# A perceiver block on one core: the next batch's context renewed in other steps, and ScalarE's seed split by head

## The chip, the cores and the metric

The kernel runs on one core of a Trainium2 chip. The metric is device time in microseconds (us) of one launch. Engines: TensorE (PE; its weight loads are listed apart as PEld), VectorE (DVE), ScalarE (ACT), GpSimd (POOL) and SyncE (SP), which issues the DMAs here. They run side by side and meet only through semaphores.

## The reference

```python
x = x + xattn(layernorm(x), ctx)     # 4 batches, 256 rows, 256 wide; ctx: 4096 keys, 192 wide; 16 heads of 64
x = x + attn(layernorm(x))           # a gated scan over the 256 rows
x = x + ffn(layernorm(x))            # 8 experts, best 2, and a shared part

def xattn(x, ctx):
    q, k, v = heads(x @ Wq), heads(ctx @ Wk), heads(ctx @ Wv)
    return merge(softmax(q @ k.T / 8) @ v) @ Wo + bo
```

The change touches only `xattn`, the first 1763 us or so of the launch.

## The kernel before

**Order of the work.** The heads are taken in pairs (8 pairs for each of 4 batches, 32 in all). Two pairs make a quad; there are 16 quads, four for each batch. A quad has 16 steps `t`, eight for each pair (`s = t % 8`), and one step handles one chunk of 512 keys of the current pair. The third argument group of `quad(it, b, g, last, final)` says whether a quad is the last of its batch and another batch follows (`last`): that is so in quads 3, 7 and 11. In them the context of the next batch must replace the old one in SBUF.

**One step on TensorE** (`scores_of`, `next_guess`, `project`, `weighted_sum`): the scores of this chunk's second half `(t, 1)`; one or two "guesses" (coarse scores of the next pair, from which only the row maxima are taken, L337); the job of this step, a projection of context chunk to keys or values that a later step needs (L308 for keys, L319 for values), with a guess in its middle; the scores of the next chunk's first half `(t+1, 0)`; another guess in some steps; and the sum of values weighted by this chunk's exponentials (L353). The scores are L345. Jobs in `JOBS` order: V K V K V V K K K K K V K V V V for t = 0 to 15. So value jobs stand at t = 0, 2, 4, 5, 11, 13, 14, 15. The guesses before, between and behind are set by `ROUNDS[s]`: round 0, 1 and 2 in s = 1, rounds 7 to 9 in s = 4, rounds 10 and 11 in s = 5, rounds 12 to 14 in s = 6, and so on; a guess `n` waits for the maximum `n-1` (`g_max`), since all use one pair of PSUM banks.

**One step on ScalarE**: the exponential of `(t, 1)` (L613); the seed of the banks for `(t+1, 0)` (L549: ScalarE writes the negated row maximum, `NM`, into two PSUM banks, one for each head, and TensorE's scores are added to it); in key steps two copies of the keys (L540); then, behind a wait that the first bank of the projection has been drained (`wait_drained`), the seed of `banks[0]` for `(t+1, 1)`, since the projection used one of these two banks; and the exponential of `(t+1, 0)`. In step 0 of a pair the seeds are arranged a little differently (L635 is a seed of one head alone, 128x512).

**One step on VectorE**: maxima of the guesses (L688); the drain of the job (L673 copies the two value banks, L669 the rests of the keys); in s = 3 and s = 4 a reciprocal and a product for the pair before (L710, L716); one more maximum in some steps.

**GpSimd** adds each block of exponentials into `acc` (L861 for the first of a pair, L865 for the others).

**The context's renewal.** It comes in four chunks j = 0 to 3, each 128 x 1536 numbers, through a single buffer `craw`. For each, SyncE issues four DMAs into `craw` (`renew(j)`, L172 and L173), ScalarE rounds `craw` into `C[:, 0:3]` (`context_hi`, L537), VectorE writes the rest `craw - C[:, 0:3]` into `C[:, 3:6]` (`context_lo`, L665), and only then may SyncE load the next chunk (`cready`). `REFRESH` says in which step ScalarE does which chunk:

```python
REFRESH = {1: 0, 3: 1, 5: 2, 7: 3}
# ScalarE, at the end of step t          # VectorE, at the end of step t + 1
```

The key jobs of the next batch, at t = 6 to 9 of a last quad, wait for chunks 0 to 3. ScalarE may write chunk j only when the old chunk's projections are over; for j = 3 this takes the value job of step 5.

Of the kernel before, what the change touches and what calls it, by code (L numbers as in the profile page):

```python
# [8 lines left out]
ACT = mybir.ActivationFunctionType  # L9
AX = mybir.AxisListType  # L10

P = 128
# [15 lines left out]
def cross_attention(nc, nb, top, d):  # L28
# [4 lines left out]
    with ctx:  # L33
# [105 lines left out]
        NORMED = [range(RT), range(RT, NR)]  # L139


        REFRESH = {1: 0, 3: 1, 5: 2, 7: 3}

        k_num = lambda it, job: 8 * it + 4 * job[1] + job[2]
        v_num = lambda it, job: 8 * it + job[1]
# [22 lines left out]
        def _(sp):  # L168
# [76 lines left out]
            def quad(it, b, g, last, final):  # L245
                of_next = lambda k: (g * 2 + k) % (HEADS // 2)

                def renew(j):
                    if j > 0:
                        sp.wait_ge(cready, b * 4 + 4 + j)  # L250
                    load_ctx(b + 1, j, craw, craw_in[0])

                if not final:
                    sp.wait_ge(k_ps, 8 * it + 4)
                    load_wk(of_next(2), 0)
                    sp.wait_ge(q_ps, 2 * it + 1)
                    load_wq(of_next(2), 0)
                if last:
                    renew(0)
                if it:  # L260
                    sp.wait_ge(out_ps, 2 * it - 1)
                    load_wo(of_next(0), 0)
                if not final:
                    sp.wait_ge(q_ps, 2 * it + 2)
                    load_wq(of_next(3), 1)
                if last:
                    load_xnT(b + 1)
                    renew(1)
                if not final:
                    sp.wait_ge(k_ps, 8 * it + 8)  # L270
                    load_wk(of_next(3), 1)
                if last:
                    renew(2)
                if not final:
                    sp.wait_ge(v_ps, 8 * it + 8)
                    load_wv((g + 1) % NG)
                if last:
                    renew(3)
                if it:
                    sp.wait_ge(out_ps, 2 * it)  # L280
                    load_wo(of_next(1), 1)
# [236 lines left out]
        def _(act):  # L518
# [20 lines left out]
            def keys_hi(slot, j, side, bank):  # L539
                act.activation(KH[:, slot, j + 4 * side, :], bank, ACT.Copy).then_inc(k_hi, 1)  # L540
# [6 lines left out]
            def seed(first_bank, row):  # L547

                act.activation(ps[:, first_bank:first_bank + 2, :].rearrange("p h (k n) -> p h k n", k=2),  # L549
                               row.unsqueeze(2).to_broadcast([P, 2, 2, ROWS]), ACT.Copy).then_inc(seeded, 1)  # L550

            act.wait_ge(c_in, 80)
            act.activation(wk[:, 0, 0:3, :], raw0k, ACT.Copy).then_inc(whi, 1)
            root(0)
# [44 lines left out]
            def quad(it, b, g, last, final):  # L599
                for t in range(PER):  # L600
                    pi, s = t // NC, t % NC
                    p, T = it * 2 + pi, it * PER + t
                    nslot = 1 - pi
                    more = not (final and pi == 1)
                    job = JOBS[t] if has_job(t, final) else None
                    banks = [score_bank(t, hf) for hf in range(2)]

                    def weights(t, hf):
                        T, bank = it * PER + t, score_bank(t, hf)
                        act.wait_ge(s_ps, 2 * T + hf + 1)  # L610
                        act.wait_ge(pv_done, T + hf + 1)
                        act.wait_ge(acc_done, 2 * T + hf + 1)
                        act.activation(PR[:, pr_slot(t, hf), :, :, :].rearrange("p h k n -> p (h k n)"),  # L613
                                       ps[:, bank:bank + 2, :].rearrange("p h n -> p (h n)"), ACT.Exp).then_inc(p_ready, 1)

                    if t == 0:
                        act.activation(warm[:], zero[:], ACT.Exp)
                    if s == 0:
                        act.wait_ge(nm_ps, p + 1)
                        row = psN.rearrange("p (h n) -> p h n", h=2)  # L620
                        seed(banks[0], row)
                        if has_job(t - 1, final):
                            wait_drained(act, it, t - 1, 0)
                        seed(banks[1], row)
                        weights(t, 0)
                    weights(t, 1)
                    if s == NC - 1 and more:
                        act.wait_ge(m_ready, p + 2)
                        max_diagonals()
                    if s < NC - 1:  # L630
                        act.wait_ge(nm_sb, p + 1)
                        act.wait_ge(p_ready, 2 * T + 2)
                        if s == 0:

                            act.activation(ps[:, banks[1], :].rearrange("p (k n) -> p k n", k=2),  # L635
                                           NM[:, 0:1, :].to_broadcast([P, 2, ROWS]), ACT.Copy).then_inc(seeded, 1)
                        else:
                            seed(banks[1], NM[:, :, :])
                    if job is not None and job[0] == "K":
                        act.wait_ge(k_ps, k_num(it, job) + 1)  # L640
                        for side in range(2):
                            keys_hi(job[1] % 2, job[2], side, [low_bank(t), psB][side])
                    if s < NC - 1:
                        if job is not None and s > 0:
                            wait_drained(act, it, t, 0)
                        act.wait_ge(p_ready, 2 * T + 1)
                        seed(banks[0], NM[:, :, :])
                        weights(t + 1, 0)
                    if last and t in REFRESH:
                        j = REFRESH[t]  # L650
                        act.wait_ge(craw_in[0], 192 + (b * 4 + j + 1) * 64)

                        old_k, old_v = {0: (5, 2), 1: (6, 4), 2: (7, 6), 3: (8, 8)}[j]
                        act.wait_ge(k_ps, 8 * it + old_k)
                        act.wait_ge(v_ps, 8 * it + old_v)
                        context_hi(j, craw[:, :, :])

            loops(quad)

# [2 lines left out]
        def _(dve):  # L662
# [111 lines left out]
            def quad(it, b, g, last, final):  # L774
                for t in range(PER):
                    pi, s = t // NC, t % NC
                    p, T = it * 2 + pi, it * PER + t
                    more = not (final and pi == 1)
                    if s == 0:
                        if p:  # L780
                            dve.wait_ge(pv_done, T + 2)
                            if p > 1:
                                dve.wait_ge(ot_ready, p - 1)
                            copy_o()
                        if more:
                            split_q(1 - pi, p + 1)
                        dve.wait_ge(seeded, 2 * T + 2)
                        dve.tensor_copy(NM[:, :, :].rearrange("p h n -> p (h n)"), psN).then_inc(nm_sb, 1)
                        if p > 1:
                            add_rows((p - 2) // NC, p - 2)  # L790
                        dve.wait_ge(p_ready, 2 * T + 2)
                        dve.wait_ge(nm_sb, p + 1)
                        dve.tensor_copy(ps[:, score_bank(t, 1) + 1, :].rearrange("p (k n) -> p k n", k=2),
                                        NM[:, 1:2, :].to_broadcast([P, 2, ROWS])).then_inc(seeded_h1, 1)
                    if s == 3 and p:
                        copy_l(p)
                    if more:
                        for n in ROUNDS[s][0:3]:
                            if n is not None:
                                chunk_max(p + 1, n)  # L800
                        if s == NC - 1:
                            negate_max(p + 1)
                    if has_job(t, final):
                        drain(it, JOBS[t], [low_bank(t), psB])
                    if s == 3 and p:
                        invert_l(p)
                    if s == 4 and p:
                        divide(p)
                    if more and ROUNDS[s][3] is not None:
                        chunk_max(p + 1, ROUNDS[s][3])  # L810
                    if last and t - 1 in REFRESH:
                        j = REFRESH[t - 1]
                        dve.wait_ge(chi, b * 4 + 4 + j + 1)
                        context_lo(j, craw[:, :, :])

# [1053 lines left out]
```

## Time and profile before

| | |
|---|---|
| Median of 3 runs | 2150.78 us (2148.16 to 2153.15) |
| Profiled execution, its own time | 2152.06 us |
| Its span in the trace | 2150.2 us |
| PE busy | 2024.6 us, 94% of the span |
| DVE, POOL, ACT busy | 67%, 67%, 61% |
| Mean granted TensorE clock | 0.98 |

The time is that of the whole launch, the span that of the instructions in the trace. Shares of busy time are means over stages with different limits; TensorE's matmuls are pipelined and their ends are modelled, so a busy TensorE need not be one at its peak. In the timelines, a time in brackets is how long the engine stood idle before the instruction, with what ended the wait.

### The profile page before, as it was taken

The page shows a single profiled execution, that of the slowest core. Times are in us where ns is not written, and L with a number is a line of the kernel's source. Part 1 is how long each engine was busy: PE and PEld are TensorE (multiplying, and loading weights), DVE is VectorE, ACT ScalarE, POOL GpSimd, SP SyncE. Part 2 cuts the span into 40 slices and gives each one's busy share as a digit, 9 for nine tenths or more (in the row PEclk, how much of TensorE's full clock was granted, in tenths as well). Part 3 has the DMA queues.
Part 4 walks back from the last instruction along what each step waited for, and adds up shares of the span by engine and source line. Part 5 has one row for each costly group of instructions (what it writes and reads, how often), then busy time and mean ns, then how long its engine had stood idle before and what let it go on. Part 6 is the DMA issues. An engine that isn't in the chain of part 4 may idle for free. (4 is left out here: it accounts for less than half of the span.)

```text
span 2150.2 us, 47291 instructions
## 1 busy us (share of the span) xinstructions
PE 2024.6 (94%) x19694; PEld 1487.3 (69%) x19694; DVE 1444.1 (67%) x1819; ACT 1310.3 (61%) x1586; POOL 1439.6 (67%) x685
## 2 busy tenths in 40 slices
PE   5899999999999999999999999999999976779998
PEld 4677777767777777777777776777777743335466
DVE  5666666766666667666666676666666626987757
ACT  4576767676767676767676767676767662021332
POOL 3577777767777777777777777777777773633227
PEclk8999999999999999999999999999999998889999
DMA  8110101110100112101001121001010004003222
GB/s 216 28 26 14 29 20 37 46 45 14 29 19 23 28 29 56 35 14 29 24 19 29 28 59 32 21 21 28 14 28 4 4 4 151 0 14 103 81 61 68
DMA packets 45762, 82.13 MB, mean 38 GB/s; under 512 B 7120, under 2 KB 29008, under 8 KB 44912
## 3 DMA queue, kind: packets, MB, share of 16 engines
q1 hardware_dynamic: 45552, 79.10, 13.1%
q8 instruction: 160, 2.62, 0.5%
q14 instruction: 50, 0.41, 0.1%
HBM read 74.03 MB, written 5.05 MB: 37 GB/s over the span
## 5 line engine op out<-in xcount | busy, mean ns | idle before, releaser
L865 POOL TENSOR_TENSOR acc<-acc,PR 128x1024 f32<-128x1024 f32 x480 | 1154.9, 2406 | 338.7 <-ACT PR L613 297.9
L688 DVE TENSOR_REDUCE amx<-ps 128x2 f32<-128x1024 f32 x512 | 624.9, 1220 | 330.4 <-PE ps L337 330.4
L613 ACT ACTIVATE PR<-ps 128x1024 f32<-128x1024 f32 x512 | 518.5, 1019 | 197.3 <-PE ps L345 192.3
L549 ACT ACTIVATE ps<-NM 128x1024 f32<-128x1024 f32 x416 | 427.2, 1028 | 194.8 <-DVE V L673 151.0
L353 PE MATMUL ps<-PR,V 128*64 128x256 f32 x4096 | 501.4, 386 | 5.8 <-ACT PR L613 5.8
L353 PEld LDWEIGHTS ps<-PR,V 128*64 128x64 f32 x4096 | 271.2, 137 | 169.1 <-issue 26.8
L345 PE MATMUL ps<-qh,KH 64*128 64x256 f32 x2048 | 322.1, 304 | 17.1 <-ACT ps L549 15.0
L319 PE MATMUL ps<-wv,C 64*128 64x256 f32 x4608 | 315.7, 281 | 1.2
L308 PE MATMUL ps<-C,wk 64*128 64x512 f32 x2304 | 310.5, 397 | 5.5 <-DVE C L665 3.9
L319 PEld LDWEIGHTS ps<-wv,C 64*128 64x128 f32 x4608 | 305.8, 187 | 12.1 <-issue 4.0
L345 PE MATMUL ps<-ql,KH 64*128 64x256 f32 x2048 | 298.2, 279 | 0.0
L345 PE MATMUL ps<-qh,KL 64*128 64x256 f32 x2048 | 298.0, 278 | 0.0
L345 PEld LDWEIGHTS ps<-qh,KH 64*128 64x128 f32 x2048 | 202.6, 185 | 110.4 <-issue 105.2
L308 PEld LDWEIGHTS ps<-C,wk 64*128 64x128 f32 x2304 | 222.7, 189 | 41.4 <-issue 8.4
L337 PE MATMUL ps<-KH,qh 64*128 64x512 f32 x1024 | 222.0, 425 | 22.3 <-DVE amx L688 13.6
L669 DVE TENSOR_TENSOR KL<-ps,KH 128x512 fp32r<-128x512 f32 x256 | 164.6, 685 | 89.3 <-ACT KH L540 89.3
L345 PEld LDWEIGHTS ps<-ql,KH 64*128 64x128 f32 x2048 | 203.3, 186 | 4.6
L345 PEld LDWEIGHTS ps<-qh,KL 64*128 64x128 f32 x2048 | 203.0, 186 | 0.0
L673 DVE COPY V<-ps 128x512 f32<-128x512 f32 x248 | 159.2, 684 | 18.9 <-PE ps L319 18.9
L540 ACT ACTIVATE KH<-ps 128x512 fp32r<-128x512 f32 x256 | 138.5, 593 | 50.2 <-PE ps L308 47.5
L1736 POOL TENSOR_TENSOR qm<-M,qr 128x512 f32<-128x512 f32 x64 | 81.6, 1275 | 125.9 <-DVE M L1504 123.7
L337 PEld LDWEIGHTS ps<-KH,qh 64*128 64x128 f32 x1024 | 99.4, 186 | 83.0 <-issue 42.6
(197 smaller groups left out, 1726.1 us busy)
## 6 DMA issues: line engine op xcount, KB each, us to landing
wk<-wk_split SPq DMA_DIRECT2D x62, 192.0 KB, 3.2
wv<-wv_split SPq DMA_DIRECT2D x30, 384.0 KB, 5.2
bc<-wm_rows SPq DMA_DIRECT2D x32, 256.0 KB, 4.2
craw<-in_ctx SPq DMA_DIRECT2D x30, 256.0 KB, 3.8
we<-in_we SPq DMA_DIRECT2D x10, 768.0 KB, 4.4
wq<-in_wq SPq DMA_DIRECT2D x32, 128.0 KB, 3.1
wo<-in_wo SPq DMA_DIRECT2D x64, 64.0 KB, 2.2
craw<-in_ctx SPq DMA_DIRECT2D x30, 128.0 KB, 3.8
```

The source lines that it names most:

```text
L308: mm = pe.matmul(out, wk[half(h), slot, 3 * w + t, :], C[half(h), 3 * c + t, j * CH:j * CH + CH], start=(i == 0), stop=(i == len(PARTS) - 1))
L319: mm = pe.matmul(out[:, k * 256:k * 256 + 256], C[half(h), 3 * c + t, keys], wv[half(h), 3 * w + t, :], start=(i == 0 and k == 0), stop=(i ...
L337: mm = pe.matmul(ps[:, 4 + h, :], qh[half(h), slot, t * P:t * P + P], KH[half(h), slot, c, :], start=True, stop=True)
L345: mm = pe.matmul(ps[:, first_bank + h, k * ROWS:k * ROWS + ROWS], keys_of[half(h), slot, c, keys], q[half(h), slot, :], start=False, stop= ...
L353: mm = pe.matmul(psO[half(h), :], V[:, c * KT + 2 * hf + k, hd * DH:hd * DH + DH], PR[:, slot, h, k, :], start=(first and hf == 0 and k == ...
L540: act.activation(KH[:, slot, j + 4 * side, :], bank, ACT.Copy).then_inc(k_hi, 1)
L549: act.activation(ps[:, first_bank:first_bank + 2, :].rearrange("p h (k n) -> p h k n", k=2), row.unsqueeze(2).to_broadcast([P, 2, 2, ROWS] ...
L613: act.activation(PR[:, pr_slot(t, hf), :, :, :].rearrange("p h k n -> p (h k n)"), ps[:, bank:bank + 2, :].rearrange("p h n -> p (h n)"), ...
L669: dve.tensor_tensor(KL[:, slot, c, :], bank, KH[:, slot, c, :].bitcast(F32), ALU.subtract).then_inc(k_lo, 1)
L673: dve.tensor_copy(V[:, k:k + 2, :].rearrange("p a n -> p (a n)"), bank).then_inc(v_sb, 1)
L688: dve.tensor_reduce(amx[:, :, t, c], psG, AX.X, ALU.max).then_inc(g_max, 1)
L865: pool.tensor_tensor(flat(acc[:, :, :, :]), flat(acc[:, :, :, :]), flat(PR[:, pr_slot(t, hf), :, :, :]), ALU.add).then_inc(acc_done, 1)
```

## The change

Two things are changed in `cross_attention`.

First, the renewal. `REFRESH` now names steps 0, 2, 4 and 5. ScalarE renews the chunk ahead of the wait for the drain and ahead of the seed of `banks[0]`, where it stood behind that seed and the exponential that follows. VectorE writes the rest at the end of the same step, no longer at the end of the next. SyncE issues chunks 2 and 3 directly behind chunk 1, ahead of the loads of `wk` and `wv`.

Second, the seed. In value steps with 0 < s < 7 that are no renewal steps, the seed of `banks[0]` (128x1024) becomes two seeds of 128x512: that of the second head, whose bank the projection doesn't use, stands ahead of the wait for the drain, that of the first head behind it. These are steps 2, 4, 5, 11, 13 and 14 of an ordinary quad, steps 11, 13 and 14 of a last one, and steps 2, 4 and 5 of the final one: 84 in all.

```diff
-        REFRESH = {1: 0, 3: 1, 5: 2, 7: 3}
+        REFRESH = {0: 0, 2: 1, 4: 2, 5: 3}
...
                 if last:
                     load_xnT(b + 1)
                     renew(1)
+                if last:
+                    renew(2)
+                    renew(3)
                 if not final:
                     sp.wait_ge(k_ps, 8 * it + 8)
                     load_wk(of_next(3), 1)
-                if last:
-                    renew(2)
-                if not final:
                     sp.wait_ge(v_ps, 8 * it + 8)
                     load_wv((g + 1) % NG)
-                if last:
-                    renew(3)
...
+            def seed_head(bank, h):
+                return act.activation(ps[:, bank + h, :].rearrange("p (k n) -> p k n", k=2),
+                                      NM[:, h:h + 1, :].to_broadcast([P, 2, ROWS]), ACT.Copy)
...
+                    def renew_hi(j):
+                        act.wait_ge(craw_in[0], 192 + (b * 4 + j + 1) * 64)
+                        old_k, old_v = {0: (5, 2), 1: (6, 4), 2: (7, 6), 3: (8, 8)}[j]
+                        act.wait_ge(k_ps, 8 * it + old_k)
+                        act.wait_ge(v_ps, 8 * it + old_v)
+                        context_hi(j, craw[:, :, :])
...
+                    split_seed = 0 < s < NC - 1 and job is not None and job[0] == "V" and not (last and t in REFRESH)
+                    if split_seed:
+                        act.wait_ge(p_ready, 2 * T + 1)
+                        seed_head(banks[0], 1)
+                    if last and t in REFRESH:
+                        renew_hi(REFRESH[t])
                     if s < NC - 1:
                         if job is not None and s > 0:
                             wait_drained(act, it, t, 0)
-                        act.wait_ge(p_ready, 2 * T + 1)
-                        seed(banks[0], NM[:, :, :])
+                        if split_seed:
+                            seed_head(banks[0], 0).then_inc(seeded, 1)
+                        else:
+                            act.wait_ge(p_ready, 2 * T + 1)
+                            seed(banks[0], NM[:, :, :])
                         weights(t + 1, 0)
-                    if last and t in REFRESH:
-                        j = REFRESH[t]
...
                     # VectorE, end of the step
-                    if last and t - 1 in REFRESH:
-                        j = REFRESH[t - 1]
+                    if last and t in REFRESH:
+                        j = REFRESH[t]
                         dve.wait_ge(chi, b * 4 + 4 + j + 1)
                         context_lo(j, craw[:, :, :])
```

## Rows read from the trace of the kernel before

**Rows 1.** Timeline of POOL: the first add of quads 3, 4, 5, 7 and 8.

```profile
390.75 1.89 POOL L861 TENSOR_TENSOR acc<-PR,zero 128x1024 f32<-128x1024 f32 x1 [3.31 <-ACT PR L613]
503.52 1.89 POOL L861 TENSOR_TENSOR acc<-PR,zero 128x1024 f32<-128x1024 f32 x1 [3.35 <-ACT PR L613]
608.56 1.89 POOL L861 TENSOR_TENSOR acc<-PR,zero 128x1024 f32<-128x1024 f32 x1 [3.30 <-ACT PR L613]
818.68 1.89 POOL L861 TENSOR_TENSOR acc<-PR,zero 128x1024 f32<-128x1024 f32 x1 [3.36 <-ACT PR L613]
932.21 1.89 POOL L861 TENSOR_TENSOR acc<-PR,zero 128x1024 f32<-128x1024 f32 x1 [3.32 <-ACT PR L613]
```

**Rows 2.** Groups of PE in quad 4: busy, mean ns, idle before.

```profile
L345 PE MATMUL ps<-qh,KH 64*128 64x256 f32 x128 | 19.9, 301 | 0.1
```

**Rows 3.** Groups of the whole span: the seed of one head.

```profile
L635 ACT ACTIVATE ps<-NM 128x512 f32<-128x512 f32 x32 | 19.3, 602 | 3.2 <-ACT PR L613 0.4
```

**Rows 4.** Timelines of quad 4, steps 0 and 1: DVE, POOL, ACT, PE.

```profile
505.63 1.29 DVE L673 COPY V<-ps 128x512 f32<-128x512 f32 x2 [0.54 <-PE ps L319]
508.66 1.23 DVE L688 TENSOR_REDUCE amx<-ps 128x2 f32<-128x1024 f32 x1 [1.74 <-PE ps L337]
505.56 2.37 POOL L865 TENSOR_TENSOR acc<-acc,PR 128x1024 f32<-128x1024 f32 x1
509.37 1.03 ACT L613 ACTIVATE PR<-ps 128x1024 f32<-128x1024 f32 x1 [2.00 <-PE ps L345]
510.08 0.40 PE L337 MATMUL ps<-KH,qh 64*128 64x512 f32 x2
```

**Rows 5.** Timelines of quad 4, steps 4 to 6: DVE, POOL, ACT, PE.

```profile
533.37 1.21 DVE L688 TENSOR_REDUCE amx<-ps 128x2 f32<-128x1024 f32 x1
535.26 1.23 DVE L688 TENSOR_REDUCE amx<-ps 128x2 f32<-128x1024 f32 x1 [0.67 <-PE ps L337]
534.07 2.40 POOL L865 TENSOR_TENSOR acc<-acc,PR 128x1024 f32<-128x1024 f32 x1 [0.90 <-ACT PR L613]
532.02 1.03 ACT L549 ACTIVATE ps<-NM 128x1024 f32<-128x1024 f32 x1 [1.27 <-DVE V L673]
539.01 1.03 ACT L549 ACTIVATE ps<-NM 128x1024 f32<-128x1024 f32 x1 [1.84 <-DVE V L673]
536.72 0.40 PE L337 MATMUL ps<-KH,qh 64*128 64x512 f32 x2
540.46 0.28 PE L345 MATMUL ps<-qh,KH 64*128 64x256 f32 x2
542.12 0.40 PE L337 MATMUL ps<-KH,qh 64*128 64x512 f32 x2
```

**Rows 6.** Timelines of quad 3 at its renewals: DVE, POOL, ACT, PE.

```profile
422.27 3.55 DVE L665 TENSOR_TENSOR C<-craw,C 128x1536 fp32r<-128x1536 f32 x1
438.32 1.75 DVE L665 TENSOR_TENSOR C<-craw,C 128x1536 fp32r<-128x1536 f32 x1
421.81 2.39 POOL L865 TENSOR_TENSOR acc<-acc,PR 128x1024 f32<-128x1024 f32 x1 [0.89 <-ACT PR L613]
431.92 1.49 ACT L537 ACTIVATE C<-craw 128x1536 fp32r<-128x1536 f32 x1 [0.54 <-DMA craw<-in_ctx]
445.68 1.48 ACT L537 ACTIVATE C<-craw 128x1536 fp32r<-128x1536 f32 x1 [1.98 <-DMA craw<-in_ctx]
427.01 0.50 PE L337 MATMUL ps<-KH,qh 64*128 64x512 f32 x2 [1.64 <-DVE amx L688]
448.22 0.39 PE L345 MATMUL ps<-qh,KH 64*128 64x256 f32 x2 [2.33 <-ACT ps L549]
```

**Rows 7.** Timelines of quad 15: DVE's product and POOL's next add.

```profile
1744.36 1.55 DVE L716 TENSOR_TENSOR Otn<-Ou,Otn 128x256 f32<-128x256 f32 x1
1745.77 2.38 POOL L865 TENSOR_TENSOR acc<-acc,PR 128x1024 f32<-128x1024 f32 x1
```

**Rows 8.** Windows view: busy us of each engine, granted clock, DMA share.

```profile
877.20:880.60 3.40, 3.35 (x20) 2.75 (x19) 1.36 (x3) 2.24 (x3) 2.57 (x2) 0.50 0.00 0
```

More of the change, by code:

```diff
@@ L645, in quad @@
                             wait_drained(act, it, t, 0)
-                        act.wait_ge(p_ready, 2 * T + 1)
-                        seed(banks[0], NM[:, :, :])
-                        weights(t + 1, 0)
-                    if last and t in REFRESH:
-                        j = REFRESH[t]
[L651 to L656, printed above, removed]
+                        if split_seed:
[3 more added lines that the diff above has]
+                            seed(banks[0], NM[:, :, :])
+                        weights(t + 1, 0)
             loops(quad)
```

## The prediction, written before the change was run

> **What bounds the kernel now.** I read the page first, for the shares: TensorE 94% busy, no other engine above 67%. Since a share is a mean over unlike stages, I then took the timeline of GpSimd and looked at the first add of every quad, which cuts the attention into equal pieces of work. The reader is to see that an ordinary quad lasts 608.56 - 503.52 = 105.04 us, but the last quad of batch 0 lasts 112.77 us and that of batch 1 113.53 us [rows 1]; the third such quad repeats the first to within 0.1 us (112.8). So the renewals cost 7.7 + 8.5 + 7.8 = 24.0 us of the launch, 1.1%. Third, the groups of TensorE within an ordinary quad: in 105 us its score matmuls, the only ones that wait for ScalarE's seeds, stood idle for 0.1 us in all [rows 2]. In an ordinary quad TensorE waits for nobody. Last, the timelines, to find in a last quad where the 7.7 us are lost, and in an ordinary one how much room each engine has where the renewals are to go.
>
> **The split seed.** It turns one activation of 1.03 us into two of 0.60 us each [rows 3] in 84 steps. The first lies in ScalarE's wait for the drain, 1.27 us in step 4 and 1.84 us in step 5 [rows 5]; the second ends 0.43 us sooner than the whole seed did. What comes sooner is the seed of `(t+1, 1)` and an exponential that TensorE uses only a projection later. In step 5 the seed ends at 540.04 and the scores that wait for it start at 540.46, behind TensorE's own work [rows 5]. With 0.1 us of idle in a quad to win [rows 2], 16 quads give 1.6 us at most. I take 0. Below nothing: 84 x 0.17 us of added ScalarE time would be 14 us if ScalarE were the bound, which its idle times exclude.
>
> **The renewals, removed costs.** All 24.0 us go with the old places: ScalarE's copy ahead of the exponential in steps 2 and 4, the wait of step 5, and the 1.98 us wait for the DMA at the pair's border, which cost TensorE 2.33 us [rows 6].
>
> **The renewals, new costs, in the times of quad 4.** Two prices come first. VectorE's rest took 1.75 us once and 3.55 us another time [rows 6]. The long one began at 422.27, while GpSimd's add ran from 421.81 to 424.20, and ended at 425.82: it stood until the add was over and then took 1.62 us. From the end of the rest to ScalarE's next copy, through four DMAs, it is 431.92 - 425.82 = 6.10 us or 445.68 - 440.07 = 5.61 us; both times ScalarE was waiting [rows 6]. SyncE's queue matters little: `wk` and `wv` are now issued behind chunk 3, in step 5 or 6, and used from step 10 on.
>
> Chunk 0, step 0. ScalarE's copy (1.48 us) fits into the 2.00 us that it is idle before the exponential of 509.37 [rows 4]: 0. The rest starts behind VectorE's drain, at 506.9, in an add that ends at 507.93 [rows 4], so it ends at 507.93 + 1.62 = 509.55 and the next maximum starts at 509.47 and not at 508.66, 0.81 us late. TensorE's guess at 510.08 follows that maximum's end (509.89) by 0.2 us and goes with it: **+0.8 us**.
>
> Chunk 1, step 2. ScalarE waits for the drain about as long as in step 5; its copy (1.48 us) fits in. The DMA has been in since 509.55 + 6.1 = 515.7. The rest falls between two adds, as the kernel before's rest of chunk 0 at this very place, which took 1.75 us in all three last quads: 0.
>
> Chunk 2, step 4. ScalarE has 1.27 us before the seed of 532.02 [rows 5], 0.2 us less than the copy; at most that much is lost, and the weighted sum of nearly 2 us that TensorE does meanwhile covers it: 0. The rest starts behind the maximum of 533.37, so at 534.5, in the add of 534.07 to 536.47 [rows 5]; with the add 0.05 us late it ends at 536.5 + 1.62 = 538.1. The next maximum, 535.26 before, starts at 538.05, 2.8 us late, and so does the guess of 536.72 [rows 5]: it moves to 539.5, and TensorE stands for 2.7 us. The kernel before shows this stall too, of 1.64 us [rows 6], from a VectorE that was further ahead.
>
> Chunk 3, step 5. It can't be copied before 538.1 + 5.6 to 6.1 = 543.7 to 544.2. ScalarE now waits for it **ahead** of the seed of `banks[0]`, the exponential and all that follows. The copy ends at 545.2 to 545.7, the seed at 546.1 to 546.6, and the scores of 540.46 start 0.15 us behind, at 546.25 to 546.75. The stall of chunk 2 lies inside this one: together **+5.8 to +6.3 us**.
>
> Rest of chunk 3. VectorE waits for the copy and then takes 1.75 us, to 547.2, and only then the maximum before the guess of 542.12 [rows 5], which would by now be due at 548.1 and comes at 548.6: **+0.45 us**. From step 6 on the quad is an ordinary one, the pair's border too.
>
> Sum for each last quad: 0.8 + 6.05 + 0.45 = 7.3 us, for three 22.0 (21.2 to 22.7), against 24.0 removed: -2.0 us.
>
> **The clock.** In the middle of the attention the granted clock fell once, at 877.2 to 880.6, to 0.50 [rows 8], the level of 1.2 GHz, behind the stalls of the second last quad; that quad is 0.7 us longer than its like [rows 1]. The other two had nearly the same stalls and no fall. In the new order TensorE is idle for 2.7 us, works for some 3.5, and is idle for some 3.2, closer together than the 1.64 and 2.33 us before. I charge one fall to each last quad at the one price that a row has, 0.7 us: +2.2 us. Bounds: no fall, 0; two falls each, at half of 3.4 us, 10 us.
>
> The Trainium skill's page "TensorE: Matmul & The Clock Gate", section "Terms", puts the penalty at the throttled time times (1 - K/N), so 3.4 us at half clock at 1.7 us; by that the three falls would be 5.1 us, not 2.2, and the sum +3.1.
>
> Total: -2.0 + 2.2 = +0.2 us on the profiled execution's 2152.06 us. That execution lies 1.3 us above the median of the runs shown, 2150.78 us, and inside their spread; on the median it makes **2151.0 us**: no difference, for which I take 0.2%, 4.3 us, as about the least that can be told.
>
> **The rivals.**
>
> *Faster, A: the rest doesn't stand behind GpSimd's add.* Then chunk 0's costs nothing, chunk 2's ends at 536.3, and chunk 3's copy starts at 541.9 to 542.4; the scores come at 544.4 to 544.9, 4.2 us late, with the 0.45 us 4.65 us for each quad, 14 us in all: -10 us, 2142 with a fall of the clock. Against it: 3.55 us, at the same place of all three last quads. Chance 0.07.
>
> The skill's page "SBUF — State Buffer", section "SBUF: two separate sides", says that a VectorE operation with two SBUF inputs and a GpSimd operation that reads SBUF hold one port pair by turns, each for its whole instruction. The 3.55 us agree [rows 6], which is why rival A gets so little.
>
> *Faster, B: the split seed is worth its 0.43 us somewhere,* by GpSimd's adds starting sooner or in steps that I take for covered: 84 x 0.1 = 8 us, 2143. Only the 0.1 us of idle in a quad speaks against it [rows 2], and ends of matmuls are modelled. Chance 0.08.
>
> *Slower: GpSimd's second add goes ahead of the waiting rest in step 4.* By then the exponential that it adds is ready too. Then the rest ends one add later, 2.4 us, and all of chunk 3 with it: 3 x 2.4 = +7.2, 2158.2 us. For it: nothing in the code orders the two. Against it: in quad 15 VectorE's product, begun at 1744.36, ended at 1745.91, 0.14 us behind the start of the next add [rows 7]; its turn came between two adds that followed each other at once. It decides from the moment that the rest is longer than 5 us. Chance 0.09.
>
> *Slower: the clock falls twice in each last quad,* or later in step 6 where TensorE has no slack: +6 to +10 us, 2157 to 2161. Chance 0.09.
>
> **How the numbers follow.** The forecast keeps 0.67; its own range, from the DMA's 5.6 us and no fall of the clock (-2.8) to its 6.1 us and three falls that each halve what TensorE does in 3.4 us (-1.3 + 5.1), is 2148 to 2155. Faster by over 0.2%: A and B, 0.15. Slower by over 0.2%: the two slower rivals, 0.18. The range for 8 in 10 takes in half of the rivals on each side: 2144.5 to 2158.5.
>
> **What would show it.** Right: last quads of 112 to 114 us; in them only steps 1 (+0.8), 5 and 6 longer than ordinary; the rest of chunk 2 at 3.5 us and that of chunk 0 at 2.7; ScalarE idle for some 6 us before the fourth copy, by the DMA; no idle of TensorE at the pair's border; ordinary quads of 105.0 us, with ScalarE's seeds at 0.60 us. Wrong: ordinary quads that change at all (the split counts), a rest of 1.75 us in step 4 (A), one above 5 us (the slower rival), or stretches at 0.50 in number.

## The result, and the profile after

Over 22 runs of each, the changed kernel takes 2147.43 us (median; 2143.65 to 2150.44), the kernel before 2150.97 us (2145.90 to 2154.49). The ratio is 0.9986, 95% interval 0.9980 to 0.9992: faster by 0.14%, 3.0 us (the two medians lie 3.5 us apart). The forecast was 2151.0 us and no difference. The time is inside its range, and the gain is smaller than the 0.2% that I took for the least that can be told; but it lies beyond its own interval, and I had forecast the wrong side of nothing, +0.2 us. What has to be explained is 3 us.

The profiled execution of the changed kernel took 2147.06 us with a span of 2145.3 us. Its page shows the same shares as before: TensorE 94%, the others 67%, 67% and 61%.

```profile
PE 2022.8 (94%) x19694; PEld 1488.2 (69%) x19694; DVE 1447.3 (67%) x1819; ACT 1319.0 (61%) x1670; POOL 1439.5 (67%) x685
```

The timeline of GpSimd, first add of quads 3, 4, 5, 7 and 8, then 11 and 12, answers to [rows 1]:

```profile
389.02 1.89 POOL L873 TENSOR_TENSOR acc<-PR,zero 128x1024 f32<-128x1024 f32 x1 [3.58 <-ACT PR L616]
500.81 1.90 POOL L873 TENSOR_TENSOR acc<-PR,zero 128x1024 f32<-128x1024 f32 x1 [3.58 <-ACT PR L616]
605.86 1.89 POOL L873 TENSOR_TENSOR acc<-PR,zero 128x1024 f32<-128x1024 f32 x1 [3.59 <-ACT PR L616]
815.99 1.89 POOL L873 TENSOR_TENSOR acc<-PR,zero 128x1024 f32<-128x1024 f32 x1 [3.58 <-ACT PR L616]
929.92 1.89 POOL L873 TENSOR_TENSOR acc<-PR,zero 128x1024 f32<-128x1024 f32 x1 [3.59 <-ACT PR L616]
1245.55 1.89 POOL L873 TENSOR_TENSOR acc<-PR,zero 128x1024 f32<-128x1024 f32 x1 [3.58 <-ACT PR L616]
1357.19 1.89 POOL L873 TENSOR_TENSOR acc<-PR,zero 128x1024 f32<-128x1024 f32 x1 [3.59 <-ACT PR L616]
```

The ordinary quad is 605.86 - 500.81 = 105.05 us, as before. The last quads are 111.79, 113.93 and 111.64 us, where they were 112.77, 113.53 and 112.85. So the whole renewal costs 6.7 + 8.9 + 6.6 = 22.2 us.

Now quad 3 step by step. VectorE, with the rests on L677, the maxima on L700 and the drain on L685:

```profile
391.13 1.29 DVE L685 COPY V<-ps 128x512 f32<-128x512 f32 x2 [0.54 <-PE ps L317]
392.33 2.73 DVE L677 TENSOR_TENSOR C<-craw,C 128x1536 fp32r<-128x1536 f32 x1
394.98 1.21 DVE L700 TENSOR_REDUCE amx<-ps 128x2 f32<-128x1024 f32 x1
...
419.35 1.21 DVE L700 TENSOR_REDUCE amx<-ps 128x2 f32<-128x1024 f32 x1
420.48 3.59 DVE L677 TENSOR_TENSOR C<-craw,C 128x1536 fp32r<-128x1536 f32 x1
423.99 1.21 DVE L700 TENSOR_REDUCE amx<-ps 128x2 f32<-128x1024 f32 x1
...
431.47 1.76 DVE L677 TENSOR_TENSOR C<-craw,C 128x1536 fp32r<-128x1536 f32 x1 [2.96 <-ACT C L535]
433.14 1.22 DVE L700 TENSOR_REDUCE amx<-ps 128x2 f32<-128x1024 f32 x1
```

GpSimd in step 4 to 5, its add of the first half and then of the second:

```profile
420.04 2.41 POOL L877 TENSOR_TENSOR acc<-acc,PR 128x1024 f32<-128x1024 f32 x1 [0.90 <-ACT PR L616]
422.60 3.67 POOL L877 TENSOR_TENSOR acc<-acc,PR 128x1024 f32<-128x1024 f32 x1
```

ScalarE in steps 5 and 6:

```profile
420.98 1.03 ACT L616 ACTIVATE PR<-ps 128x1024 f32<-128x1024 f32 x1 [1.02 <-PE ps L343]
...
429.95 1.49 ACT L535 ACTIVATE C<-craw 128x1536 fp32r<-128x1536 f32 x1 [6.82 <-DMA craw<-in_ctx]
431.34 1.01 ACT L547 ACTIVATE ps<-NM 128x1024 f32<-128x1024 f32 x1
432.29 1.01 ACT L616 ACTIVATE PR<-ps 128x1024 f32<-128x1024 f32 x1
433.51 1.03 ACT L616 ACTIVATE PR<-ps 128x1024 f32<-128x1024 f32 x1 [0.21 <-PE ps L343]
...
439.89 1.03 ACT L616 ACTIVATE PR<-ps 128x1024 f32<-128x1024 f32 x1 [0.41 <-PE ps L343]
```

And TensorE at the four places where I had expected it late:

```profile
396.25 0.50 PE L335 MATMUL ps<-KH,qh 64*128 64x512 f32 x2 [0.51 <-DVE amx L700]
...
425.26 0.80 PE L335 MATMUL ps<-KH,qh 64*128 64x512 f32 x2 [2.42 <-DVE amx L700]
...
432.50 0.39 PE L343 MATMUL ps<-qh,KH 64*128 64x256 f32 x2 [1.98 <-ACT ps L547]
...
434.55 0.43 PE L335 MATMUL ps<-KH,qh 64*128 64x512 f32 x2
```

The reader is to see the chain as a whole. The rest of chunk 2 begins at 420.48 in an add that runs to 422.45, and ends at 424.07. The copy of chunk 3 follows at 429.95, 5.9 us later, after ScalarE stood for 6.82 us; the seed ends at 432.35, and the scores start 0.15 us behind it. From one second exponential to the next, step 5 takes 433.51 - 420.98 = 12.53 us, where an ordinary one takes 6.36. The other 0.5 us of the quad lie in step 1 (6.80 us against 6.33). The kernel before had spread its loss: steps 1, 3, 5 and 7 of its quad 3 were 0.6, 0.8, 3.4 and 2.4 us longer than ordinary ones. The stall at the pair's border is gone: step 7 takes 8.16 us, as in an ordinary quad (8.15).

### The profile page after: what moved, and what is told of

It is laid out like the page before. It is cut to its first block and busy times, and to the rows that moved or that the text cites. A ratio compares the mean times of both kernels' runs of the same rounds, so it can differ in the third digit from the quotient of the medians.

```text
span 2145.3 us, 47291 instructions
## 1 busy us (share of the span) xinstructions
PE 2022.8 (94%) x19694; PEld 1488.2 (69%) x19694; DVE 1447.3 (67%) x1819; ACT 1319.0 (61%) x1670; POOL 1439.5 (67%) x685
## 5 line engine op out<-in xcount | busy, mean ns | idle before, releaser
L700 DVE TENSOR_REDUCE amx<-ps 128x2 f32<-128x1024 f32 x512 | 625.0, 1221 | 325.9 <-PE ps L335 325.9
L547 ACT ACTIVATE ps<-NM 128x1024 f32<-128x1024 f32 x332 | 340.7, 1028 | 45.1 <-DVE KL L681 25.9
L685 DVE COPY V<-ps 128x512 f32<-128x512 f32 x248 | 159.2, 684 | 18.9 <-PE ps L317 18.9
```

The costliest lines, as they stand in the source:

```text
L685: dve.tensor_copy(V[:, k:k + 2, :].rearrange("p a n -> p (a n)"), bank).then_inc(v_sb, 1)
L700: dve.tensor_reduce(amx[:, :, t, c], psG, AX.X, ALU.max).then_inc(g_max, 1)
```

## The experiments

Five kernels, and three further profiles of the two kernels unchanged. Each of the five was timed against the kernel before on the same chip. "Excess" is what the three last quads take above three ordinary ones of 105.05 us.

### The split seed alone

The kernel before, and in ScalarE's step:

```diff
+                    split_seed = 0 < s < NC - 1 and job is not None and job[0] == "V"
+                    if split_seed:
+                        act.wait_ge(p_ready, 2 * T + 1)
+                        seed_head(banks[0], 1)
                     if s < NC - 1:
                         if job is not None and s > 0:
                             wait_drained(act, it, t, 0)
-                        act.wait_ge(p_ready, 2 * T + 1)
-                        seed(banks[0], NM[:, :, :])
+                        if split_seed:
+                            seed_head(banks[0], 0).then_inc(seeded, 1)
+                        else:
+                            act.wait_ge(p_ready, 2 * T + 1)
+                            seed(banks[0], NM[:, :, :])
```

> The kernel before with the split seed alone, in all its value steps (93 seeds, those of the last quads included); the renewals as they were. Theory: in an ordinary quad TensorE waits for nobody, so the split is worth nothing: ordinary quads 105.05 us, last quads 112.8, ratio to the kernel before 1.000 within 0.1%. Rival: what the change gained comes from the split; then ordinary quads are 0.2 us shorter and the ratio is 0.9985.

Measured: 2150.67 us, ratio 0.9995 (0.9986 to 1.0004). The interval alone would still leave room for a gain of 0.14%; the profile decides it. Nine of its twelve ordinary quads take 105.03 to 105.11 us, and quads 8 and 9 take 105.33 and 105.24 us where the kernel before has 105.39 and 105.21, so nothing is gained there. (Quad 0 varies between 103.97 and 104.81 us over all ten profiles, whatever the kernel.) The excess is 24.4 us, with two falls of the clock in it.

### The moved renewals alone

```diff
-                    split_seed = 0 < s < NC - 1 and job is not None and job[0] == "V" and not (last and t in REFRESH)
+                    split_seed = False
```

> The changed kernel with the whole seed of 1.03 us everywhere, so the moved renewals alone. Theory: all of the gain is here: last quads 111.7 us where the clock doesn't fall (1.1 us less than before each), ordinary quads 105.05, ratio 0.9985. Rival: the renewals are a wash and the split brought the gain: ratio 1.000.

Measured: 2148.98 us, ratio 0.9985 (0.9976 to 0.9994), the same as with the split. Its last quads took 113.49, 111.63 and 111.50 us. In the first the clock fell twice for 3.4 us, once inside the wait for the fourth copy and once behind it, over step 6; in the second it fell once, inside the wait. The timeline of GpSimd gives the third, in which it did not fall:

```profile
1246.63 1.89 POOL L873 TENSOR_TENSOR acc<-PR,zero 128x1024 f32<-128x1024 f32 x1 [3.30 <-ACT PR L616]
1358.13 1.90 POOL L873 TENSOR_TENSOR acc<-PR,zero 128x1024 f32<-128x1024 f32 x1 [3.32 <-ACT PR L616]
```

111.50 us: with no fall of the clock, and with the shortest turn of the DMAs in any profile of this order (5.61 us from the rest of chunk 2 to the copy of chunk 3), a renewal in the new order costs 6.45 us. The whole gain of the change sits in the moved renewals. Which part of them brings it (the other steps, the place ahead of the seed, the rest in the same step, SyncE's new order) no run separates.

### Chunk 3 in a buffer of its own

`spare` is 128 x 3 x 512; `accf` and `xnT` become views of two of its parts, GpSimd's fold waits until the rest of chunk 3 is written, and `xnT` is loaded after it.

```diff
                 def renew(j):
+                    if j == 3:
+                        sp.wait_ge(l_ps, 2 * it)
+                        load_ctx(b + 1, j, spare[:, :, :], craw_in[1])
+                        return
                     if j > 0:
                         sp.wait_ge(cready, b * 4 + 4 + j)
                     load_ctx(b + 1, j, craw, craw_in[0])
```

> The changed kernel, but chunk 3 has a buffer of its own (made of new space, the fold's accf and xnT; xnT is loaded after it), so that its DMA runs while chunk 2 is still in use. Theory: the long step 5 is the chain rest of chunk 2, four DMAs, copy of chunk 3, seed; without the DMAs in it step 5 keeps only what the late maximum costs, 2.5 us: 8.9 us instead of 12.5, last quads 108.2 us, ratio to the kernel before 0.993. Rival: step 5 is long because the rest of chunk 2 and what follows on VectorE is late; then it stays near 12 us and the ratio near 0.9985.

Measured: 2138.02 us, ratio 0.9942 (0.9930 to 0.9954). ScalarE's copy of chunk 3 now waits for TensorE's projection, no longer for a DMA:

```profile
424.18 1.03 ACT L554 ACTIVATE ps<-NM 128x1024 f32<-128x1024 f32 x1
429.11 1.48 ACT L542 ACTIVATE C<-spare 128x1536 fp32r<-128x1536 f32 x1 [3.90 <-PE ps L324]
```

and TensorE's stall for the late maximum stands as it did in the changed kernel:

```profile
427.33 0.80 PE L342 MATMUL ps<-KH,qh 64*128 64x512 f32 x2 [2.42 <-DVE amx L710]
```

Step 5 took 9.05 us in the second of the three last quads, as worked out (8.9), and that quad 108.41 us. In the others, where the granted clock fell to 0.50 from 427.3 and from 1277.2 for 3.4 us, it took 10.5 and 10.6 us, and the quads 109.69 and 109.79 us. The rival is out: the DMAs between the two chunks made the larger part of step 5.

### The rest of chunk 2 sooner

```diff
-                    if more and ROUNDS[s][3] is not None:
+                    if more and ROUNDS[s][3] is not None and not (last and t == 4):
                         chunk_max(p + 1, ROUNDS[s][3])
                     if last and t in REFRESH:
                         ...
                         context_lo(j, craw[:, :, :])
+                    if last and t == 4:
+                        chunk_max(p + 1, ROUNDS[s][3])
```

> The changed kernel, with VectorE writing the rest of chunk 2 ahead of the last maximum of step 4 instead of behind it, so before GpSimd's add of the next step begins. Theory (the two can't run at the same time, and the one that starts second stands): the rest takes 1.75 us and not 3.59, ends 3.0 us sooner, and the whole chain to the copy of chunk 3 with it: step 5 9.5 us instead of 12.5, last quads 108.8, ratio to the kernel before 0.994. Rival (the rest is slow in this step for another cause): the rest still takes 3.5 us, ends 1.2 us sooner, step 5 11.3 us, ratio 0.997.

Measured: 2141.54 us, ratio 0.9960 (0.9944 to 0.9976). VectorE in step 4 of quad 3, and ScalarE's copy of chunk 3:

```profile
419.61 1.75 DVE L677 TENSOR_TENSOR C<-craw,C 128x1536 fp32r<-128x1536 f32 x1
421.28 1.21 DVE L700 TENSOR_REDUCE amx<-ps 128x2 f32<-128x1024 f32 x1
```

```profile
427.40 1.49 ACT L535 ACTIVATE C<-craw 128x1536 fp32r<-128x1536 f32 x1 [4.01 <-DMA craw<-in_ctx]
```

The same operation on the same tile takes 1.75 us and not 3.59, by nothing but its place ahead of the add. The quad is 108.93 us, step 5 9.72 us, as the theory had it. The gain came out smaller than expected (a ratio of 0.996 and not 0.994), and the profile shows two causes, in its second and third last quads of 111.03 and 111.32 us. One is the DMAs. In the second, the rest of chunk 2 and the copy of chunk 3 are

```profile
843.80 1.75 DVE L677 TENSOR_TENSOR C<-craw,C 128x1536 fp32r<-128x1536 f32 x1
852.34 1.48 ACT L535 ACTIVATE C<-craw 128x1536 fp32r<-128x1536 f32 x1 [4.78 <-DMA craw<-in_ctx]
```

so the turn of the buffer, from the end of the one to the start of the other, took 852.34 - 845.55 = 6.79 us; in the third it took 7.18, in quad 3 6.04. SyncE issued the four DMAs in 2.4 us in all three, so the transfers themselves took longer; why, no run shows. The other cause is the clock, which fell for 3.4 us in each of the two. With the longer turns taken off in full (0.75 and 1.14 us), 1.35 and 1.25 us are left for it.

### Both, and the rests where GpSimd is idle

The kernel with the buffer of its own, and:

```diff
         REFRESH = {0: 0, 2: 1, 4: 2, 5: 3}
+        RESTS = {0: 0, 2: 1, 5: 2, 6: 3}
...
-                    if last and t in REFRESH:
-                        j = REFRESH[t]
+                    if last and t in RESTS:
+                        j = RESTS[t]
                         dve.wait_ge(chi, b * 4 + 4 + j + 1)
```

> The kernel of e3 (chunk 3 in a buffer of its own), and VectorE writes the rest of chunk 2 at the end of step 5 and that of chunk 3 at the end of step 6, where GpSimd stands idle by the timelines. Theory: with the DMAs and the port both out of the chain nothing is left but the 0.5 us of chunk 0: steps 5 and 6 as in ordinary quads, last quads 105.6 us, ratio to the kernel before 0.9895 (22 us). Rival: a rest of 1.75 us on VectorE delays the maxima wherever it stands, about 1 us for each of the two: last quads 107.5, ratio 0.992.

Measured: 2129.67 us, ratio 0.9896 (0.9877 to 0.9915): 22 us faster than the kernel before, 19 us faster than the changed one, and nearly all of what the renewals cost (24.0 us in the first profile, 25.2 us in the mean of three, below). What is left is 3.2 us. GpSimd's first adds of quads 3 and 4, then VectorE in steps 5 and 6 of quad 3:

```profile
390.21 1.89 POOL L884 TENSOR_TENSOR acc<-PR,zero 128x1024 f32<-128x1024 f32 x1 [3.58 <-ACT PR L624]
496.31 1.89 POOL L884 TENSOR_TENSOR acc<-PR,zero 128x1024 f32<-128x1024 f32 x1 [3.59 <-ACT PR L624]
```

```profile
425.45 1.28 DVE L696 COPY V<-ps 128x512 f32<-128x512 f32 x2
426.64 1.75 DVE L688 TENSOR_TENSOR C<-craw,C 128x1536 fp32r<-128x1536 f32 x1
428.31 1.22 DVE L711 TENSOR_REDUCE amx<-ps 128x2 f32<-128x1024 f32 x1
...
434.24 1.75 DVE L688 TENSOR_TENSOR C<-spare,C 128x1536 fp32r<-128x1536 f32 x1
```

The quad is 106.10 us, and the other two 106.1 as well; expected was 105.6. The clock fell in none of the three. Steps 1, 6 and 7 are 0.5, 0.15 and 0.4 us longer than ordinary. The rival (1 us for each rest) asked for 107.5.

### The clock once more

Both kernels, unchanged.

> The kernel before, once more, for the clock alone. Theory: falls of the clock behind the stalls of the last quads come and go from one execution to the next, in this kernel as in the changed one: last quads of 112.8 us, or up to 0.8 more where the clock falls. Rival: the kernel before keeps its clock but for rare falls, the changed kernel doesn't.

> The kernel before, a further time, for the clock alone: as for the first.

> The changed kernel, once more, for the clock alone. Theory: one or two falls in the last quads, those inside the wait for the fourth copy free, those behind it up to 2.3 us: last quads 111.7 to 114 us. Rival: a fall costs the same wherever it comes.

Measured: the kernel before 2148.51 and 2152.72 us, with an excess of 25.6 and 26.1 us; the changed kernel 2146.02 us, with last quads of 111.98, 114.09 and 111.82 us, an excess of 22.7. In both further profiles of the kernel before the clock fell in the second and in the third last quad. So it comes and goes there too, as the theory had it, but the lengths missed it: quads without a fall took 113.15 and 113.17 us and not 112.8, and those with one up to 114.23, 1.4 us above that and not 0.8.

What the theory lacked is the DMAs. The lines are the rest of chunk 2 and the copy of chunk 3 in quad 3 of the last profile, in which the clock did not fall:

```profile
438.25 1.75 DVE L665 TENSOR_TENSOR C<-craw,C 128x1536 fp32r<-128x1536 f32 x1
446.19 1.48 ACT L537 ACTIVATE C<-craw 128x1536 fp32r<-128x1536 f32 x1 [2.56 <-DMA craw<-in_ctx]
```

The turn took 446.19 - 440.00 = 6.19 us, where the first profile had 5.61 [rows 6], and ScalarE stood for 2.56 us and not 1.98. In the kernel before, two such turns lie on the path of each last quad, that before the third copy and that before the fourth. The next table gives their sum, and what the quad would take if each microsecond of it beyond the first row's counted in full:

| Profile, quad | Two turns, us | Quad by that, us | Quad measured, us | Fall of the clock |
|---|---|---|---|---|
| first, 3 | 11.71 | 112.77 | 112.77 | none |
| first, 11 | 11.82 | 112.88 | 112.85 | none |
| second, 3 | 12.13 | 113.19 | 113.15 | none |
| third, 3 | 12.16 | 113.22 | 113.17 | none |
| first, 7 | 11.35 | 112.41 | 113.53 | 3.4 us |
| second, 7 | 11.63 | 112.69 | 113.51 | 3.4 us |
| second, 11 | 12.05 | 113.11 | 114.11 | 3.4 us |
| third, 7 | 12.04 | 113.10 | 113.81 | 3.4 us |
| third, 11 | 12.34 | 113.40 | 114.23 | 3.4 us |

Without a fall the turns alone give the quad to within 0.05 us. With one, 0.7 to 1.1 us are left, and that is the price of the fall at this place.

The windows view of the third profile of the kernel before, and then that of the changed kernel's first profile (length, busy us of PE, PEld, DVE, ACT and POOL with instructions, granted clock, DMA share, GB/s):

```profile
877.60:881.00 3.40, 3.40 (x28) 3.20 (x26) 1.60 (x3) 2.50 (x4) 1.57 (x1) 0.51 0.00 0
1307.70:1311.10 3.40, 3.40 (x24) 3.13 (x24) 1.84 (x3) 2.61 (x3) 1.96 (x2) 0.51 0.00 0
```

```profile
424.60:428.00 3.40, 2.74 (x22) 2.54 (x22) 2.51 (x4) 0.00 (x0) 1.67 (x1) 0.53 0.66 174
858.10:864.90 6.80, 5.55 (x32) 4.98 (x34) 4.12 (x3) 4.11 (x5) 4.53 (x2) 0.51 0.41 87
1281.30:1284.70 3.40, 2.93 (x24) 2.61 (x26) 2.51 (x4) 0.00 (x0) 1.48 (x1) 0.53 0.78 213
```

In the changed kernel, the first fall (from 424.8, just inside its window) has ScalarE at 0.00 busy: it stands in the wait for the fourth copy, and whatever TensorE does more slowly it then waits for ScalarE anyway. Five last quads in the new order have such a fall and no other, in the two profiles of the changed kernel and in that of the renewals alone. From the 111.50 us without a fall, and with the one turn of each counted in full, they should take 111.67 to 111.94 us if the fall is free, and each is within 0.05 us of its own value. So a fall inside the wait costs nothing that can be told. The fall from 858.3 lasts 6.8 us and begins 1.5 us behind the end of the wait (the copy started at 856.81), so it lies over the end of step 5 and step 6; that quad took 113.93 us, 2.3 us more than its turn explains, and its like in the further profile 2.2 us more. In the kernel with a buffer of its own, where no long wait covers it, a fall of 3.4 us made the quad 1.3 to 1.4 us longer. So the rival (one price for each fall) fell, and the theory held, but for the number of falls, three in the further profile and not one or two.

How often the clock falls over many executions can be read from the mean granted clock of the timed runs. On one chip it is 0.9797 over 23 runs of the kernel before and 0.9783 over 11 runs with the renewals moved alone, each mean with a standard error below 0.0003; the 22 runs of the changed kernel have 0.9784. The difference is about 6 us more at half clock in each launch. So the clock does fall more in the new order. In the three profiles of it, half or more of the time at half clock in the last quads lies inside the wait for the fourth copy, where it costs nothing.

## Why the prediction was right and wrong

**Right: the mechanism of the new order, and nearly every time in it.** The long step was forecast at +5.8 to +6.3 us over an ordinary one and is +6.17 us. The rest of chunk 2 was to take about 3.6 us and end 1.62 us behind the add; it took 3.59 us. The rest of chunk 0 was forecast at 2.7 us and took 2.73. The DMAs took 5.9 us (forecast 5.6 to 6.1). No stall is left at the pair's border, ordinary quads are unchanged, and the split is worth nothing that can be measured; its seeds are 0.59 us, against the 0.60 of [rows 3]. The order of VectorE and GpSimd was as taken: the second add, ready when the first ended, is listed from 422.60 but took 3.67 us, since the waiting rest went between. So the slower rival by the port is out, and both faster ones too.

**Wrong, step one: "TensorE's guess at 510.08 follows that maximum's end (509.89) by 0.2 us and goes with it: +0.8 us".** The maximum was 0.8 us late as forecast, and the step only 0.47 us longer (6.80 against 6.33). Where a guess really waits, it starts within 0.06 us of the maximum's end: 394.98 + 1.21 = 396.19, then 396.25 with 0.51 us of idle. The 0.2 us of the kernel before was thus no latency but room: TensorE was still busy with its own queue. Some more was taken up later in the step. Three times 0.33 is 1.0 us.

**Wrong, step two: "Rest of chunk 3 ... +0.45 us".** The guess came 2.05 us behind the scores (432.50 to 434.55), 0.39 us later than in an ordinary step (540.46 to 542.12, [rows 5]), nearly as forecast (0.45), and without a wait in its row; but step 6 as a whole took 439.89 - 433.51 = 6.38 us against an ordinary 6.33. The delay was gone one exponential later. Which wait took it up, ScalarE's or one on TensorE's queue, no run here separates. Three times 0.4 is 1.2 us.

**Wrong, step three: "All 24.0 us go with the old places".** They are the cost of the old renewals in one execution, and I took it for the kernel's. Two further profiles gave 25.6 and 26.1 us; the mean of the three is 25.2. The larger part of the difference is the DMAs: the six turns on the path add up to 34.9 us in the first profile and to 35.8 and 36.5 in the others, 0.9 and 1.7 us more. The rest is the clock, whose falls cost 1.1, 1.8 and 1.5 us in the three. I had both lengths of the turn before me, 6.10 and 5.61 us, and used them as the range of the new kernel, but not of the kernel before, which has six turns on its path where the new order has three.

**Right by luck: the clock, "one fall to each last quad at the one price that a row has, 0.7 us: +2.2 us".** The falls of the first profile cost nothing, 2.3 us and nothing, those of the second nothing, 2.2 us and nothing, and those of the renewals alone 1.4 us in all, in the mean 2.0. The sum is near and its parts are not. The 1.7 us for each fall that stands beside it in the prediction was reached by none of 3.4 us; the dearest cost 1.4. The price was off as well: the quad that it was read from had turns 0.4 us shorter than its like, so its fall cost 1.1 us. Of the slower rival "the clock falls twice in each last quad, or later in step 6", the second half came true, in one last quad of each of these three profiles.

In all, the three profiles in the new order (changed, changed again, renewals alone) have an excess of 22.2, 22.7 and 21.5 us, mean 22.1. Against 25.2 that is -3.1 us, near the measured -3.0. The forecast had 24.2 against 24.0: 2.1 us too much after (steps one and two), 1.2 us too little before (step three). So the prediction failed by three terms of the sum, none of them more than a tenth of a percent of the time, which happened to point the same way.

The Trainium skill's page "SBUF — State Buffer", section "SBUF: two separate sides", says that the one of the two that starts first keeps the port pair for the whole instruction. The runs bear that out from both sides: the rest takes 3.59 us when it starts in an add, and 1.75 us when it starts ahead of one. In that second case (the rest of 419.61 to 421.36) it is GpSimd's add, listed from 420.32, that takes 3.26 us and not 2.4.

## What to carry to other kernels

When a price is a gap between two operations, ask first whether the second one waits: only a row with idle time and a named releaser is a latency, and a gap without it is room to be taken off. When work is moved past a single buffer, follow the buffer's whole turn (last reader, DMA, next reader), since the chain from the rest of chunk 2 over 5.9 us of DMA and the copy to the seed gave back most of what the better places had won (that a copy behind the seed would have avoided it is not shown); a second buffer and the writers placed in GpSimd's idle time took 22 us where the change took 3. And where single events of less than 2 us decide, read more than one execution of the kernel before, and take off what the DMAs' turn explains before you give a price to the clock.

## What the runs showed of the hardware

A fall of the granted clock has no price of its own. With the turns of the DMAs taken off, the same 3.4 us at half clock cost nothing that can be told (0.05 us) inside a wait for a DMA, 0.7 to 1.1 us at a pair's border, and 1.25 to 1.4 us in steps 5 and 6 where nothing covered it; one of 6.8 us that began behind the wait cost 2.2 to 2.3 us.

The turn of a single buffer (end of the last reader, four DMAs, start of the next reader that waits for them) varies from quad to quad of one execution and between executions of the same kernel. In the kernel before it was 5.61 to 6.32 us in 18 cases, in the new order 5.61 to 6.18 in nine, and in the kernel with the rest of chunk 2 sooner 6.04, 6.79 and 7.18.

VectorE and GpSimd meet at a shared port as well, and not only through semaphores. There the one that waits was served ahead of an operation that became ready while it waited: GpSimd's add, ready before the first had ended, was listed as begun 0.15 us behind it and ended only when the rest of VectorE (to 424.07) and its own 2.2 us were over. While it waits, the blocked operation is listed as busy, on either engine: 3.59 for 1.75 us on VectorE, 3.67 for 2.4 us on GpSimd.
